# Small constants in one transfer, splits and readouts at later places, four head slots and seven raw slots, and the numeric part of the first cross layer ahead of the numeric part of W0

**Trace summary.** How to read it: one execution, slowest core, us unless ns; L and a number is a source line. 1 busy time by engine, 2 the same in 40 slices (tenths; PEclk the granted TensorE clock), 3 DMA queues, 4 the chain that set the end, 5 groups by cost and what they waited for, 6 DMA issues and landing times.

```text
span 472.3 us, 4529 instructions; the slowest of 8 cores (463.0 to 472.3 us)
## 1 busy us (share of the span) xinstructions
PE 394.4 (84%) x1818; PEld 339.1 (72%) x1818; DVE 329.2 (70%) x218; ACT 267.5 (57%) x202; POOL 38.2 (8%) x36
## 2 busy tenths in 40 slices
PE   0620787999998997897897999799996976899998
PEld 0410666999976985796784898699984754689997
DVE  0601968878785784785895776578964658978894
ACT  1542256768615762757872564577554366856661
POOL 1877200000000000000200000000000000000000
PEclk9975788999997999999999899799998879899999
DMA  8999899999996899797599599689899659799910
GB/s 227 287 288 323 287 316 337 311 334 348 342 334 248 292 324 327 272 333 277 209 305 339 219 333 320 253 306 313 316 326 350 216 209 353 242 333 318 357 43 1
DMA packets 19307, 135.43 MB, mean 287 GB/s; under 512 B 3159, under 2 KB 4722, under 8 KB 6866
## 3 DMA queue, kind: packets, MB, share of 16 engines
q1 hardware_dynamic: 17342, 133.79, 82.0%
q0 software_dynamic: 896, 0.92, 1.5%
q10 hardware_dynamic: 1048, 0.42, 0.4%
HBM read 135.00 MB, written 0.13 MB: 286 GB/s over the span
## 4 chain that ended last, share of the span: by engine, by line
PE 66%; DVE 13%; ACT 9%; issue 6%; DMA 5%; ACTq 0%; POOL 0%
PE ps L588 62%; DVE w_lo L515 10%; ACT w_hi L408 7%; DMA bias<-biases 5%; PE ps L541 2%; DVE x L443 2%; ACT wfh L348 1%; PE ps L634 1%; PE ps L676 0%; PE ps L557 0%; ACT xT_hi L354 0%; POOL wfh L327 0%; DVE hT_hi L494 0%; PE ps L548 0%; PE ps L567 0%
## 5 line engine op out<-in xcount | busy, mean ns | idle before, releaser
L515 DVE TENSOR_TENSOR w_lo<-raw,w_hi 128x2624 fp32r<-128x2624 f32 (+9 forms) x128 | 286.4, 2283 | 68.1 <-ACT w_hi L408 67.6
L408 ACT CAST w_hi<-raw 128x2624 fp32r<-128x2624 f32 (+9 forms) x128 | 237.0, 1898 | 44.3 <-PE ps L588 44.1
L588 PE MATMUL ps<-w_hi,xT_hi 128*128 128x438 f32 (+3 forms) x252 | 62.1, 382 | 13.3 <-ACT w_hi L408 13.0
L588 PE MATMUL ps<-w_lo,xT_hi 128*128 128x438 f32 (+3 forms) x252 | 60.2, 373 | 1.9 <-DVE w_lo L515 1.9
L588 PE MATMUL ps<-w_hi,xT_lo 128*128 128x438 f32 (+3 forms) x252 | 60.6, 376 | 0.0
L588 PEld LDWEIGHTS ps<-w_hi,xT_hi 128*128 128x128 f32 (+1 forms) x252 | 46.1, 195 | 20.1 <-issue 17.7
L588 PE MATMUL ps<-w_hi,x0T_hi 128*128 128x438 f32 (+2 forms) x196 | 53.8, 374 | 4.4 <-issue 3.0
L588 PE MATMUL ps<-w_hi,f_blocks 128*128 128x438 f32 (+5 forms) x98 | 31.6, 462 | 30.6 <-ACT w_hi L408 18.0
L588 PEld LDWEIGHTS ps<-w_lo,xT_hi 128*128 128x128 f32 (+1 forms) x252 | 47.0, 195 | 8.6 <-DVE w_lo L515 5.9
L588 PE MATMUL ps<-w_hi,x0T_lo 128*128 128x438 f32 (+2 forms) x196 | 53.0, 370 | 0.0
L588 PEld LDWEIGHTS ps<-w_hi,xT_lo 128*128 128x128 f32 (+1 forms) x252 | 49.0, 199 | 3.0
(11 more groups left out here) (65 smaller groups left out, 184.9 us busy)
## 6 DMA issues: line engine op xcount, KB each, us to landing
raw<-stream SPq DMA_DIRECT2D x60, 1312.0 KB, 8.0
raw<-stream SPq DMA_DIRECT2D x17, 1313.0 KB, 9.4
raw<-stream SPq DMA_DIRECT2D x16, 1024.0 KB, 6.7
raw<-stream SPq DMA_DIRECT2D x4, 1280.0 KB, 5.5
raw<-stream SPq DMA_DIRECT2D x6, 438.0 KB, 11.0
raw<-stream SPq DMA_DIRECT2D x3, 656.0 KB
raw<-stream SPq DMA_DIRECT2D x2, 512.0 KB, 5.3
raw<-stream SPq DMA_DIRECT2D x1, 657.0 KB
```

Of the source, the lines that this page charges most:

```text
L408: nc.scalar.copy(slot(w_hi, i, a, b), slot(raw, i, a, b)).then_inc(s_hi, 1)
L515: nc.vector.tensor_tensor(slot(w_lo, i, a, b), slot(raw, i, a, b), slot(w_hi, i, a, b), ALU.subtract).then_inc(s_lo, 1)
L588: return nc.tensor.matmul(ps[:, ph.bank0 + c, 0:n], st[where, pos, :], moving[where, a:a + n], start=start, stop=stop, skip_group_check=ph ...
```

**Starting point.**

| | before |
|---|---|
| median of 3 runs | 473.36 us (471.12 to 473.5) |
| the profiled execution | 474.1 us, span of its slowest core 472.3 us |
| spans of the 8 cores | 463.0 to 472.3 us |
| granted TensorE clock, mean | 0.931 |
| busy: TensorE, VectorE, ScalarE, GpSimd | 84%, 70%, 57%, 8% |
| read from memory | 135.0 MB, 286 GB/s over the span |

**Task.**

```python
x0 = concatenate([u, it, num_vec, cat_vec])        # 1024 x 2624, num_vec = 13 * 64 columns
x = x0
for i in range(4):
    x = x0 * (x @ Wc[i] + bc[i]) + x               # Wc[i] 2624 x 2624
h = relu(x0 @ W0 + b0)                             # W0 2624 x 1024
for i in range(3):
    h = relu(h @ Wh[i] + bh[i])                    # Wh[i] 1024 x 1024
return sigmoid(concatenate([x, h]) @ Wf + bf)
```

**Patch.** All small constants but `fold` and the features lie side by side in one tensor `small` (128 rows); it comes with one transfer at the head of SyncE's queue, ahead of the weights. `fold` and the features come with one transfer on ScalarE's queue. N0 goes ahead of NM. The head ring has four slots, the raw ring seven. Transposes, splits, readouts, relus and the spreading of `wf` stand at other places of the tile list, most of them later. The readout of the numeric products' heads and rests is placed separately for ScalarE and VectorE.

```diff
-RAW, HEADS = 8, 3
+RAW, HEADS = 7, 4
...
-    Phase("NM", ("w0", 0), "num", [BANK, BANK], DENSE_BANK, NUM_PAIRS[:2] + [[(NUM_ROWS[6], 6)], NUM_PAIRS[2]], half=2,
-          cuts={0: 0}, loads={0}),
-    Phase("N0", ("wc", 0), "num", CROSS, 0, NUM_ORDER, half=5, cuts={6: TWOS}),
+    Phase("NM", ("w0", 0), "num", [BANK, BANK], DENSE_BANK, NUM_PAIRS[:2] + [[(NUM_ROWS[6], 6)], NUM_PAIRS[2]], half=2),
+    Phase("N0", ("wc", 0), "num", CROSS, 0, NUM_ORDER, half=5, cuts={0: TWOS, 6: TWOS}, loads={0}),
...
-ORDER = ["NM", "N0", "L0", "Ma", "L1", "H0a", "L2", "H1a", "N3", "H2a", "L3"]
+ORDER = ["N0", "NM", "L0", "Ma", "L1", "H0a", "L2", "H1a", "N3", "H2a", "L3"]
...
-TURNS = {("N0", 5): [("x0", 0)], ("L0", 1): [("x0", 1)], ("L0", 5): [("x0", 2)], ("L0", 8): [("x0", 3)],
-         ("Ma", 1): [("x1", 0)], ("L1", 1): [("x1", 1)], ("L1", 3): [("x1", 2)], ("L1", 5): [("x1", 3)],
-         ("Mb", 1): [("x1", 4)], ("L1", 8): [("x1", 5)], ("L1", 10): [("h0", 0)], ("L1", 12): [("h0", 1)],
-         ("H0a", 1): [("x2", 0)], ("L2", 1): [("x2", 1)], ("L2", 3): [("x2", 2)], ("L2", 5): [("x2", 3)],
-         ("H0b", 1): [("x2", 4)], ("L2", 8): [("x2", 5)], ("L2", 10): [("h1", 0)], ("L2", 12): [("h1", 1)],
+TURNS = {("N0", 6): [("x0", 0)], ("L0", 2): [("x0", 1)], ("L0", 5): [("x0", 2)], ("L0", 8): [("x0", 3)],
+         ("Ma", 2): [("x1", 0)], ("L1", 1): [("x1", 1)], ("L1", 3): [("x1", 2)], ("L1", 5): [("x1", 3)],
+         ("Mb", 0): [("x1", 4)], ("L1", 8): [("x1", 5)], ("L1", 10): [("h0", 0)], ("L1", 12): [("h0", 1)],
+         ("L2", 0): [("x2", 0)], ("L2", 2): [("x2", 1)], ("L2", 4): [("x2", 2)], ("L2", 6): [("x2", 3)],
+         ("H0b", 0): [("x2", 4)], ("L2", 8): [("x2", 5)], ("L2", 11): [("h1", 0)], ("L2", 13): [("h1", 1)],
          ("N3", 3): [("h2", 0)], ("N3", 5): [("h2", 1)]}
-SPLITS = {("N0", 6): [("x0", 0)], ("L0", 2): [("x0", 1)], ("L0", 6): [("x0", 2)], ("L0", 9): [("x0", 3)],
-          ("L1", 0): [("x1", 0)], ("L1", 2): [("x1", 1)], ("L1", 4): [("x1", 2)], ("L1", 6): [("x1", 3)],
-          ("Mb", 2): [("x1", 4)], ("L1", 9): [("x1", 5)], ("L1", 11): [("h0", 0)], ("L1", 13): [("h0", 1)],
-          ("L1", 15): [("y", 0)], ("L1", 16): [("y", 1)], ("L1", 17): [("y", 2)], ("L1", 18): [("y", 3)],
...
+PLACES = [(ph.name, t) for ph, t in TILES]
+def later(at, n):
+    return PLACES[PLACES.index(at) + n]
+SPLIT_AFTER = {("N0", 6): 1, ("Ma", 2): 1, ("L1", 1): 1, ("L2", 0): 0, ("L2", 2): 1}
+SPLITS = {later(at, SPLIT_AFTER.get(at, 2)): groups for at, groups in TURNS.items()}
+SPLITS.update({("L1", 15): [("y", 0)], ("L1", 17): [("y", 1)], ("L1", 19): [("y", 2)], ("L2", 9): [("y", 3)]})
...
-X_OUT = {("Ma", 0): "L0", ("H0a", 0): "L1", ("H1a", 0): "L2"}
+X_OUT = {("Ma", 2): "L0", ("L2", 0): "L1", ("N3", 0): "L2"}
...
-RELU_OUT = {("L1", 0): "Ma", ("L1", 7): "Mb", ("L2", 0): "H0a", ("L2", 7): "H0b", ("N3", 0): "H1a", ("N3", 2): "H1b"}
+RELU_OUT = {("L1", 1): "Ma", ("L1", 8): "Mb", ("L2", 1): "H0a", ("L2", 8): "H0b", ("H1b", 0): "H1a", ("N3", 3): "H1b"}
...
-BANK_AFTER = {"Mb": 1, "H0b": 3, "H1a": 4, "H1b": 5, "H2a": 6}
-LOGIT_OUT = {("L3", 1): [6], ("L3", 4): [7], ("L3", 14): [0, 1]}
+BANK_AFTER = {"Mb": 1, "H1b": 5, "H2a": 6}
+LOGIT_OUT = {("L3", 2): [6], ("L3", 6): [7], ("L3", 14): [0, 1]}
...
-FW_OUT = {("N0", 1): "NM", ("L0", 0): "N0", ("H2a", 0): "N3"}
-FW_NO = {"NM": 0, "N0": 2, "N3": 8}
-NUM_PE, NUM_OUT = ("N0", 3), ("N0", 4)
+FW_HEADS = {("NM", 1): "N0", ("L0", 1): "NM", ("H2a", 1): "N3"}
+FW_RESTS = {("NM", 2): "N0", ("L0", 1): "NM", ("L3", 0): "N3"}
+FW_NO = {"N0": 0, "NM": 6, "N3": 8}
+NUM_PE, NUM_OUT = ("N0", 1), ("N0", 3)
...
-SCALE_F = ("L1", 14)
-SPREAD_PE = {("L2", 2): 0, ("L2", 4): 1}
-SPREAD_OUT = {("L2", 3): 0, ("L2", 5): 1}
+SCALE_F = ("L2", 16)
+SPREAD_PE = {("L2", 12): 0, ("L2", 15): 1}
+SPREAD_OUT = {("L2", 14): 0, ("L2", 17): 1}
...
+SMALL_AT, _col = {}, 0
+for _name, _n in (("idx", NF), ("idx_c", 3 * NF), ("f", NUM_TILES * BLOCK), ("bias", P), ("ident", P), ("v", P),
+                  ("marks", N_HB), ("wfc", len(LOOKED_UP)), ("f_wf", NUM_TILES)):
+    SMALL_AT[_name] = (_col, _col + _n)
+    _col += _n
+SMALL_COLS = _col
...
         @block.sync
         def _(sp):
+            sp.dma_start(small[:], small_in).then_inc(s_small, 16)
...
-            act.dma_start(idx[:], idx_in).then_inc(s_idx, 16)
-            act.dma_start(idx_c[:], idx_cst).then_inc(s_idx, 16)
-            act.dma_start(f_raw[:].rearrange("p t c -> p (t c)"), f_in).then_inc(s_f_in, 16)
-            act.dma_start(bias[0:N_BIAS_ROWS], bias_in).then_inc(s_bias_in, 16)
+            act.dma_start(h[0:N_NUM + 1, 0:N_NUM * EMB + P], fold).then_inc(s_fold, 16)
             act.wait_ge(s_one, 1)
             nc.scalar.activation(warm[:], one[:], ACT.Sigmoid)
-            act.dma_start(feat, feats).then_inc(s_feat, 16)
-            act.dma_start(num_fold, fold).then_inc(s_feat, 16)
-            act.dma_start(ident[:], ident_in).then_inc(s_ident, 16)
-            act.dma_start(v_raw[:], v_in).then_inc(s_v_in, 16)
-            act.dma_start(marks[:], marks_in).then_inc(s_marks, 16)
-            act.wait_ge(s_f_in, 16)
+            act.wait_ge(s_small, 16)
             f_heads()
...
+                if opens and ph.name == "NM":
+                    pe.wait_ge(s_num, 2)
+                    pe.wait_ge(s_rest["x0"], 1)
```

More of the change, by code:

```diff
@@ L164 @@
+FW_RESTS = {("NM", 2): "N0", ("L0", 1): "NM", ("L3", 0): "N3"}
+FW_NO = {"N0": 0, "NM": 6, "N3": 8}
+NUM_PE, NUM_OUT = ("N0", 1), ("N0", 3)
 BIAS_HEADS, BIAS_RESTS, V_SPLIT = ("N0", 0), ("N0", 0), ("N0", 2)
-SCALE_F = ("L1", 14)
-SPREAD_PE = {("L2", 2): 0, ("L2", 4): 1}
-SPREAD_OUT = {("L2", 3): 0, ("L2", 5): 1}
+SCALE_F = ("L2", 16)
+SPREAD_PE = {("L2", 12): 0, ("L2", 15): 1}
+SPREAD_OUT = {("L2", 14): 0, ("L2", 17): 1}
 ONES_X = ("N3", 1)
-SP_BIAS_OUT, SP_WF, SP_FW_BIAS, SP_ROWS, SP_L3_BIAS = 12, 14, 18, 20, 86
+SP_BIAS_OUT, SP_FW_BIAS, SP_ROWS, SP_L3_BIAS = 12, 18, 20, 86
@@ L191, in chunk_done, with build @@
             return PE_BEFORE[i] + c - ph.spans[t][0] + 1
-def build(nc, stream, table, idx_in, idx_cst, feats, fold, v_in, f_in, f_scale, ident_in, bias_in, marks_in, wf_col, out):
+def build(nc, stream, table, small_in, fold, out):
     f32, f32r, i32 = mybir.dt.float32, mybir.dt.float32r, mybir.dt.int32
@@ L215, in build, with part_of @@
                  "h": sb("hT_lo", [P, HT, P], f32r)}
-        f_raw = sb("f_raw", [P, NUM_TILES, BLOCK])
+        small = sb("small", [P, SMALL_COLS])
+        def part_of(name):
+            return small[:, SMALL_AT[name][0]:SMALL_AT[name][1]]
+        f_raw = part_of("f").rearrange("p (t c) -> p t c", c=BLOCK)
         f_blocks = sb("f_blocks", [P, NUM_TILES, 4, BLOCK], f32r)
-        f_wf = sb("f_wf", [P, NUM_TILES])
-        v_raw, v = sb("v_raw", [P, P]), sb("v", [P, P], f32r)
+        f_wf, v_raw, v = part_of("f_wf"), part_of("v"), sb("v", [P, P], f32r)
         fw_dense = st_hi["h"][:].rearrange("p t c -> p (t c)")
@@ L223, in build @@
         y_tmp = wfh[:, 0:BANK]
-        wfc = sb("wfc", [P, n_up])
-        ident = sb("ident", [P, P])
+        wfc, ident = part_of("wfc"), part_of("ident")
         num_fold, feat = h[0:N_NUM + 1, 0:N_NUM * EMB], h[0:N_NUM + 1, N_NUM * EMB:N_NUM * EMB + P]
-        bias, bias_hi, bias_lo = sb("bias", [P, P]), sb("bias_hi", [P, P], f32r), sb("bias_lo", [P, P], f32r)
+        bias, bias_hi, bias_lo = part_of("bias"), sb("bias_hi", [P, P], f32r), sb("bias_lo", [P, P], f32r)
         rows = sb("rows", [P, BANK], f32r)
-        marks, sel = sb("marks", [P, N_HB]), sb("sel", [P, N_HB, P], f32r)
-        idx, idx_ok = sb("idx", [P, NF], i32), sb("idx_ok", [P, NF], i32)
-        idx_c, idx_f = sb("idx_c", [P, 3, NF]), sb("idx_f", [P, 3, NF])
+        marks, sel = part_of("marks"), sb("sel", [P, N_HB, P], f32r)
+        idx, idx_ok = part_of("idx").bitcast(i32), sb("idx_ok", [P, NF], i32)
+        idx_c, idx_f = part_of("idx_c").rearrange("p (k n) -> p k n", k=3), sb("idx_f", [P, 3, NF])
         part, res = sb("part", [P, 8]), sb("res", [1, P])
@@ L234, in build @@
         ps = ctx.enter_context(nc.psum_tensor("ps", [P, 8, BANK], f32))
[L236 to L239, removed]
+        s_small, s_fold, s_idx_ok = sem("s_small"), sem("s_fold"), sem("s_idx_ok")
+        s_f_hi, s_f, s_f_scaled = sem("s_f_hi"), sem("s_f"), sem("s_f_scaled")
+        s_v_hi, s_v = sem("s_v_hi"), sem("s_v")
+        s_bias_split, s_bias_out = sem("s_bias_split"), sem("s_bias_out")
         s_fw_bias, s_l3_bias, s_rows = sem("s_fw_bias"), sem("s_l3_bias"), sem("s_rows")
-        s_marks, s_sel, s_one, s_wf = sem("s_marks"), sem("s_sel"), sem("s_one"), sem("s_wf")
+        s_sel, s_one = sem("s_sel"), sem("s_one")
         s_spread, s_wfh = sem("s_spread"), sem("s_wfh")
@@ L279, in _ @@
                                      b[0:N_BIAS_ROWS].bitcast(f32)).then_inc(s_bias_out, 16)
-                if i == SP_WF:
-                    sp.dma_start(wfc[:], wf_col).then_inc(s_wf, 16)
-                    sp.dma_start(f_wf[:], f_scale).then_inc(s_wf, 16)
```

(66 more changed lines are left out.)

**Estimate beforehand.** The prediction took late constants to bound the start and TensorE to bound the kernel from 46 us on, with splits and readouts between its stretches. 473.4 - 20 - 10 + 3 = 446.4, or 446 us; 8 in 10 between 436 and 459.

**Effect.** The kernel now needs 10.6% less time.

| | before | after |
|---|---|---|
| median | 473.43 us (471.12 to 474.17) | 423.36 us (422.36 to 424.14) |
| ratio | | 0.894, interval 0.890 to 0.898 |
| spans of the 8 cores | 463.0 to 472.3 us | 412.6 to 422.3 us |
| granted TensorE clock, mean, slowest core | 0.931 | 0.972 |
| busy TensorE, VectorE, ScalarE | 84%, 70%, 57% | 91%, 78%, 64% |

Of all executions behind the times here one was slow: one of the kernel with the new start, the new rings and the old places took 492.0 us, with the four cores of one die at granted clocks of 0.78 to 0.81, and the ratios leave it out.

A forecast was written before the change was run, and what follows sets the result against it.

The forecast's parts named there:

- right stall: Kernel start: VectorE's 17.6 us standstill up to 45.7 us ahead of `sel`, awaiting late constants, would go.
- the start: Up to L0's end: packed constants let L0 end about 24 us earlier, at about 107 us; 20 us counted.
- later places and the fourth head slot: Between 131 and 423 us: they take about 10 us of TensorE's gaps around readouts and head splits.
- the smaller raw ring: Stream behind L0: one raw slot less costs lead, remaining 104 MB need 315 GB/s; 3 us taken back.
- The step that failed: the middle: Between 131 and 423 us: TensorE idle 32 us around readouts and head splits, about 10 us of it recoverable.
- The way to the other side: Seven-slot ring starves each splitting engine in turn, early gain given back, about 476 us; slower given 0.03.

The follow-up runs named there:

- the places alone: Kernel before with only transposes, splits, readouts, relus, spreading and logits from Ma on moved, with the waits that go with them; 427.77 us, ratio 0.902.
- The start alone: Kernel before with packed constants, N0 ahead of NM and the new places up to L0; old rings, old places from Ma on; 460.7 us, ratio 0.972.

**Why the prediction missed: right direction and right stall, but the middle's cause and size wrong.**

The forecast was 446 us with a range of 436 to 459; measured were 423.4. It had three terms: 20 us for the start (packed constants and all up to the end of L0), 10 us for later places and the fourth head slot together, and 3 us given back by the smaller raw ring. Below, the middle is the time from the end of L0 to the start of L3, 279.9 us before and 244.9 us after.

**The main cause.** The relus of the dense layers stood one tile too early in ScalarE's program, ahead of the split of the next phase's first weight tile. ScalarE reached them while TensorE was still in the dense products and waited, 50.2 us over six relus; so the next tile was not split when TensorE wanted it. TensorE stood still for 2.1 to 3.5 us behind each of the six, 16.9 us together. Behind four of them it then ran at about half speed for a while (behind the first, six matmuls in 2.53 us instead of 1.47, and a granted clock of 0.69 over 11 us, a mix of the two levels 1.2 and 2.4 GHz). With only these six relus placed one or two tiles later the kernel took 443.1 us instead of 474.8: 31.7 us, beside 50.1 for the whole change. In the middle TensorE was then idle 14.5 us instead of 32.6, and its busy time fell from 247.4 to 236.8 us. With all places from Ma on changed, and the old start and rings, it took 427.8 us instead of 473.5: 45.7 us. Placing fourteen splits of activations two tiles behind their transposes instead of one, alone, took 10.7 us off. That leaves 3 us, if the two add up, for readouts, spreading, scaling, logits and transposes together. Neither that they add up nor any of these alone was tried.

The Trainium skill says on the page "PSUM — Partial Sum Buffer", under "Engine vs sequencer instructions", that the queues of ScalarE, VectorE and GpSimd are strict FIFO. The trace agrees: no weight split passed the relu that waited 9.82 us, and the next one started 0.96 us after that relu began.

**The step that failed: the middle.** The prediction read 32 us of idle TensorE between 131 and 423 us, put it down to readouts and head splits, and took 10 us of it, for later places and a fourth head slot; the middle became 35.0 us shorter. Three things were wrong. First, the cause: the relus, which gave most of it, are not named. One of the splits that the prediction read as a pause of its own, at 361.3 us, stood right behind a relu that had waited 10.09 us:

```profile
360.83 0.60 ACT L390 ACTIVATE h<-ps 128x512 f32<-128x512 f32 x1 [10.09 <-PE ps L588]
```

That the change also moved the relus, and so reached further than the reasons given for it, was luck. Second, the share was too small: with the places alone TensorE's idle time in the middle fell from 32.6 to 5.4 us, so 27.2 us of it could be had. Third, another loss was not priced at all: the busy time itself fell by 18.9 us, from 247.4 to 228.4, for the same matmuls to within two, as the granted clock rose from 0.94 to 1.00. By an estimate from these figures the clock makes up most of that, as 247.4 us at 0.94 are 232.5 us at 1.00. The clock of 0.94 stood in the lines that the prediction read; it rose to 1.00 with nothing changed but the places, so it came with the pauses.

**The start: the stall went as forecast, the gain was too high, and worth far less in company.** VectorE's stall of 17.6 us, put down to the late constants, was gone once they came packed at the head of the queue, ready at 5.6 us. But L0 was to end with its own data at 107 us, and it ended at 116 with TensorE busy 39.1 of the last 40 us (stretch, its length, then the busy times, TensorE's first):

```profile
76.00:116.00 40.00, 39.08 (x192) 34.36 (x191) 29.85 (x15) 24.90 (x15) 0.00 (x0) 1.00 1.00 341
```

By the rates of this trace the 31 MB of weights up to the end of L0 had come at some 99 us (an estimate), so L0 still ended with TensorE's backlog. (At the rates that the prediction used, 31 MB take 103 us and not its 104, which changes little.) The start alone took 12.8 us off, not 20. Beside the new places it was worth 2.3 us (427.8 with the places alone, 425.5 with the start as well, both with the old rings). The reason, as the traces of these runs show it, is the stream: once the middle no longer pauses, the transfers are 1.00 busy in it at 336 to 339 GB/s. The old start stalls the engines but not the transfers: at the end of L0 they have moved 40.3 MB, and with this store the middle takes 233.8 us, TensorE idle 5.4. With the new start they have moved 37.4 MB at that point, ScalarE waits 82.0 us for data over the run instead of 1.6, and the middle takes 244.1 us. The 2.9 MB less are 8.7 us at 336 GB/s.

**The lost raw slot and the fourth head slot: no effect shown.** With the new start and the old places the kernel took 461.8 us with seven and four slots and 460.7 with eight and three. With start and places it took 425.5 us with eight and three (ratio 0.894 to 0.900) and 423.4 with seven and four (0.890 to 0.898). Neither the 3 us given back nor a gain from the head slot can be told from nothing.

**The way to the other side came in part, but not through the smaller ring.** The prediction feared that seven raw slots would starve the splitting engines and give the early gain back, to about 476 us. ScalarE does wait for the stream now (76.2 us in 49 waits), and most of the early gain is given back: 12.8 us of the start alone become 2.3 beside the new places. But the waits are as long with eight raw slots (82.0 us), and the total stays far below 476 us, as what the places gain is kept.

**What to carry to other kernels.**

In a program that runs in order, a step that waits for another engine must stand far enough behind that engine's work that the tile needed next has been prepared already; look for the waits of the helping engines and ask what stands behind each of them in the same program. Price a pause of TensorE twice, once for the pause and once for the slow clock that can follow it: here the places alone took 27.2 us of idle time and 18.9 us of busy time out of the middle. When two repairs both end at the same limit, such as the weight stream, their gains do not add: the 12.8 us of the start alone became 2.3 us beside the new places.

**What the runs showed of the hardware.**

- In the kernel before, a pause of 2.14 us with TensorE otherwise busy was followed by six matmuls in 2.53 us, where 1.47 us was measured without the pause. Over the 11 us stretch the granted clock was 0.69, a mix of the two levels 1.2 and 2.4 GHz. Not every pause did this at once: behind one of 3.04 us in the same execution six such matmuls took 1.43 us, and the granted clock of the 9 us around it was 1.00.
- Small transfers on a second queue beside a full stream came later and later in the kernel before: `idx_c` (42 KB), issued at 1.2 us, let VectorE go at 8.0 us; `bias` (62 KB), issued at 2.1 us, let ScalarE go at 27.5 us; and `sel`, which needs `marks` (4 KB), issued at 5.6 us, started at 45.7 us. The profile does not name what `sel` waited for, so that the last wait was the one for `marks` is argued from the program. The packed 374.5 KB, issued at 0.75 us ahead of the stream, let VectorE go at 5.6 us. Whether the packing or the place at the head of the stream's queue does it was not tried apart.
- The Trainium skill's page "TensorE: Matmul & The Clock Gate" says, under "Seeing it yourself", to budget 1.95 GHz for sustained dense matmul on all cores. The profiled execution of the kernel with the places alone does not agree: with all eight cores at work its slowest core had a granted clock of 1.00 over the 233.8 us of the middle, and 36 matmuls of 438 columns took 7.17 us there, 0.199 us each, where 438 columns at 1.95 GHz would need 0.225 us. For this execution the measurement decides; it does not show that the lower clock never comes. The line, from the chain that ended last:

```profile
162.50 7.17 PE ps L595 x36
```
